# A graph layer kernel on one core: two aggregates queued behind another instruction, and the wait for the last stores placed behind a branch

## The chip, the cores and the metric

The kernel runs on one core of a Trainium2 chip. The metric is the device time of one execution in microseconds, lower is better. One more execution was recorded by the hardware profiler; all rows below are from it.

## The reference

64 graphs ("batches") of 128 nodes with 128 features are normalised, sent through one layer that uses the edge weights through a filter network, normalised again, and sent through two steps that use the same weights as a matrix:

```python
h = jnp.maximum(_layernorm(x, axis=-1), 0.0)
x = x + _L0_gnn_ref(h, adj, adj, W1, b1, W2, b2, Wa, Wd1, bd1, Wd2, bd2)
h = jnp.maximum(_layernorm(x, axis=-1), 0.0)
x = x + _L1_gnn_ref(h, adj, W, b)

# _L0: for each edge (i, j) with weight e and A = e
g = jnp.exp(coeff * diff * diff)                 # 64 Gaussians of the distance
h = ssp(jnp.einsum('bijg,fg->bijf', g, W1) + b1)
Wf = (jnp.einsum('bijf,gf->bijg', h, W2) + b2) * Am
y = jnp.einsum('bjf,bijf->bif', rf, Wf * Am)
y = ssp(y @ Wd1.T + bd1) @ Wd2.T + bd2
# _L1, twice: h = swish((adj @ h) @ W + b)
```

The adjacency is sparse, about three edges in a hundred beside the diagonal.

## The kernel before

**Tiling.** Each batch's edges are packed into a list of 10 tiles of 128 slots. TensorE expands the node values to the slots with a one-hot matrix Q (`psT<-parts,Q`), ScalarE copies what it expanded into KG, VectorE makes from it the scatter weights Wsc and the edge values, and three steps later TensorE makes the filters (`psT<-wT,hid`), VectorE the messages, and TensorE adds these up per node in psY.

**Staging.** The program is written out by hand for each engine as one queue of `NB + 8 = 72` steps, NB = 64 batches, one step a batch. Whatever belongs to pairs of batches (normalisations, dense layers) is done for two batches at once at fixed steps after the pair: the residual and the second normalisation at an even step b for the pair s_e = b − 6 (`E_STEP`), the first step of the second layer at the odd step b − 7, and the second step of the second layer at the even step b for the pair s_2 = b − 8 (`Z2_STEP`). So in one even step two different pairs are at work. A semaphore orders each producer and consumer; every engine works through its own queue in order.

**What the change touches on VectorE.** `even_step` issues, in this order: statistics of the first normalisation for a new pair, the residual x2 (L740), the lists and messages of tiles 0 and 1 (L639, L647), `statistics2(s_e, 0)` (two `bn_stats`, L625), `statistics(f, 1)` (two `bn_aggr` of the new pair, L629), `statistics2(s_e, 1)` (two `bn_aggr` of x2 into mv2, L629 also), `silu(s_2.pair, 2, 0)` (zs, L681: the bias is added to TensorE's product of hnT and the layer's weights, `psM<-cst,hnT`), `sum_out` (yT, L672), and tiles 2 and 3.

**Who reads what they write.** mv2 goes to GpSimd (`deviations`, L1103, L1104, L1107, L1110: tt2, rs2, nm2), from there to ScalarE's `second_norm` (L989, hs), and from there to TensorE's `neighbours(s_e, 1)`, the last thing but one in its step. GpSimd goes on with `centred` for a new pair (L1117 to L1126), `split_adjacency` (L1094, L1096) and the result of the pair s_2 (L1164). zs goes to ScalarE (zabs L925, zexp L927, zln L930, after its copy KG of tiles 2 and 3) and then to VectorE's zsig (L685). TensorE's transposes of a new adjacency (L418) write the PSUM bank that zs reads, and wait for zs.

**The end.** SyncE starts each pair's store (L314) once the result is written, and waits for the last store of either buffer at L328. With that the first block ends (L1203). All engines meet at its end and then start a second block, a general path for inputs that don't fit the lists. There each engine waits for flag_d, loads the flag into a register (L1239) and branches (L1244 on SyncE, L1271 on TensorE, L1307 on VectorE, L1430 on GpSimd, L1368 on ScalarE) past the general path, as the flag is zero here. The engines meet again at L1237, and the program ends.

Of the kernel before, what the change touches and what calls it, by code (L numbers as in the profile page):

```python
# [77 lines left out]
def wait(eng, sem, count):  # L78

    if count > 0:  # L80
        eng.wait_ge(sem, count)
# [5 lines left out]
def build(nc, x, adj, packed, rows, slots, out):  # L87
    NB = x.shape[0]
# [3 lines left out]
    with ctx:  # L92
# [6 lines left out]
        def sem(name):  # L99
            return ctx.enter_context(nc.semaphore(name))  # L100
# [104 lines left out]
        S = {k: sem(k) for k in names}  # L205
# [16 lines left out]
        def rf_pair(b):  # L222

            return b + 4 if b.p2 == 0 else b + 3
# [8 lines left out]
        def last_pair(o):  # L233

            return o.n == NB - 2

        def steps(eng, step):

            for n in range(NB + 8):
                step(Batch(n))  # L240
# [32 lines left out]
        @block.sync  # L273
        def _(sp):
            def load_x(q):

                wait(sp, S["h1_d"], 2 * q.pair - 2)
                sp.dma_start(xin[q.pp][:, :, :], x[bass.ds(q.n, 2)].rearrange("b n d -> n b d"))\
                  .then_inc(S[f"x_in{q.pp}"], 16)

            def load_adj(q):

                wait(sp, S["adjTp"], q.pair - 1)
                wait(sp, S["maskN_d"], q.pair - 1)
                sp.dma_start(adjin[q.pp][:, :, :], adj[bass.ds(q.n, 2)].rearrange("b n d -> n b d"))\
                  .then_inc(S[f"a_in{q.pp}"], 16)

            def step(b):
                if b.p2 == 0 and (b + 4).within(NB):
                    load_adj(b + 4)  # L290
                if b.p2 == 0 and (b + 6).within(NB):
                    load_x(b + 6)
                if b.p2 == 1 and (b + -3).within(NB):
                    q = b + -3
                    wait(sp, S["xb_d"], q.pair - 1)
                    sp.dma_start(xpost[q.pp][:, :, :], x[bass.ds(q.n, 2)].rearrange("b n d -> n b d"))\
                      .then_inc(S[f"xp_in{q.pp}"], 16)
                m = b + -1
                if m.within(NB):

                    sp.wait_ge(S["erow_d"], m.n + 1)
                    sp.dma_start(e_dram[bass.ds(m.n, 1)].rearrange("b t p -> (b t) p"), erow[m.p2][:, :])\
                      .then_inc(S["e_out"], 16)
                    sp.wait_ge(S["e_out"], 16 * m.n + 16)
                    wait(sp, S["dsq_d"], m.n - 1)
                    for s in range(2):
                        src = e_dram[bass.ds(m.n, 1), s * TILES // 2:(s + 1) * TILES // 2]
                        sp.dma_start(eb[m.p2][s * NG:(s + 1) * NG, :],
                                     src.rearrange("b t p -> b (t p)").to_broadcast((NG, HALF)))\
                          .then_inc(S[f"eb_in{m.p2}"], 16)  # L310
                o = b + -(Z2_STEP + 1)
                if b.p2 == 1 and o.within(NB):
                    sp.wait_ge(S["res_d"], o.pair + 1)
                    sp.dma_start(out[bass.ds(o.n, 2)].rearrange("b n d -> n b d"), res[o.pp][:, :, :])\  # L314
                      .then_inc(S[f"o_out{o.pp}"], 16)

            load_adj(Batch(0))
            sp.dma_start(cst[:, 0:C_W], packed[:, 0:C_W]).then_inc(S["wa_in"], 16)
            load_x(Batch(0))
            sp.dma_start(iota[:, :], slots.to_broadcast((P, T))).then_inc(S["iota_in"], 16)  # L320
            sp.dma_start(cst[:, C_W:C_ALL], packed[:, C_W:C_ALL]).then_inc(S["w_in"], 16)
            load_x(Batch(2))
            load_adj(Batch(2))
            sp.dma_start(row_bc[:, :], rows.to_broadcast((P, R_ALL))).then_inc(S["row_in"], 16)
            load_x(Batch(4))
            steps(sp, step)
            for k in range(2):
                sp.wait_ge(S[f"o_out{k}"], 16 * NB // 4)  # L328

        @block.tensor  # L330
        def _(pe):
# [277 lines left out]
        def _(dve):  # L609
# [64 lines left out]
            def silu(d, n, stage):  # L674

                at = 2 * d + n
                if stage == 0:
                    dve.wait_ge(S["z_p"], at)
                    dve.wait_ge(S["row_in"], 16)
                    wait(dve, S["st_d"], at - 1)  # L680
                    v.tensor_tensor(zs[:, :, :], psA, lb_bc, ALU.add).then_inc(S["zs_d"], 1)  # L681
                if stage == 1:
                    dve.wait_ge(S["zln_d"], at)
                    wait(dve, S["zgate_d"], at - 1)
                    v.scalar_tensor_tensor(zsig[:, :, :], zs[:, :, :], 0.0, zln[:, :, :], ALU.min, ALU.subtract)\  # L685
                     .then_inc(S["zsig_d"], 1)
                if stage == 2:
                    dve.wait_ge(S["zgate_d"], at)
                    wait(dve, S["hn_p2" if n == 1 else "res_d"], d)
                    v.tensor_tensor(hs[n][:, :, :], zs[:, :, :], zgate[:, :, :], ALU.mult).then_inc(S["st_d"], 1)  # L690
# [103 lines left out]
            def even_step(b):  # L794
                f, q, nxt, y = rf_pair(b), prep_pair(b), b + 1, b + -4
                s_e, s_2 = b + -E_STEP, b + -Z2_STEP
                if f.within(NB):
                    statistics(f, 0)
                if s_e.within(NB):
                    residual(s_e)  # L800
                lists_and_messages(b, 0)
                if s_e.within(NB):
                    statistics2(s_e, 0)
                if f.within(NB):
                    statistics(f, 1)
                if s_e.within(NB):
                    statistics2(s_e, 1)
                if s_2.within(NB):
                    silu(s_2.pair, 2, 0)
                if y.within(NB):  # L810
                    sum_out(y)
                lists_and_messages(b, 2)
                if s_2.within(NB):
                    silu(s_2.pair, 2, 1)
                if nxt.within(NB):
                    distances(nxt)
                if q.within(NB):
                    adjacency_out(q.pair)
                lists_and_messages(b, 4)
                if nxt.within(NB):  # L820
                    owners(nxt)
                if q.within(NB):
                    ranks_out(q.pair)
                lists_and_messages(b, 6)
                if s_2.within(NB):
                    silu(s_2.pair, 2, 2)
                    if last_pair(s_2):
                        last_result(s_2)
                if q.within(NB):
                    degrees(q.pair)  # L830
                lists_and_messages(b, 8)
# [405 lines left out]
        with nc.Block() as general:  # L1237
            def needed(eng):
                return eng.value_load(flag[0:1, 0:1], min_val=0, max_val=2 * P)  # L1239

            @general.sync
            def _(sp):
                sp.wait_ge(S["flag_d"], 1)
                with sp.If(needed(sp) > 0):  # L1244
                    with sp.Fori(0, NB) as b:
                        sp.wait_ge(G["out"], 16 * b)
                        settle(sp, S)
                        sp.dma_start(gx, x[bass.ds(b, 1)].rearrange("b n d -> (b n) d")).then_inc(G["x"], 16)
                        sp.dma_start(gadj, adj[bass.ds(b, 1)].rearrange("b n d -> (b n) d"))\
                          .then_inc(G["adj"], 16)  # L1250
                        with sp.Fori(0, NQ) as q:
                            n = b * NQ + q

                            once, head, rows, tail = (len(p.split()) for p in ORDER["dve"])
                            sp.wait_ge(G["dve"], b * (head + NQ * rows + tail) + q * rows + once + head)
                            settle(sp, S)
                            src = adj[bass.ds(b, 1), bass.ds(q * ROWS, ROWS), :].rearrange("b i j -> b (i j)")
                            sp.dma_start(geb, src.to_broadcast((NG, 512))).then_inc(G["eb"], 16)
                        after(sp, "res", b)
                        settle(sp, S)  # L1260
                        sp.dma_start(out[bass.ds(b, 1)].rearrange("b n d -> (b n) d"), res[0][:, 0, :])\
                          .then_inc(G["out"], 16)
                    sp.wait_ge(G["out"], 16 * NB)

            @general.tensor
            def _(pe):
# [205 lines left out]
```

## Time and profile before

| | us |
|---|---|
| median of 3 runs | 779.18 |
| lowest and highest run | 777.05, 779.79 |
| the profiled execution, its own time | 780.13 |
| its span in the trace | 778.4 |
| TensorE busy in the span | 757.0 |
| VectorE, ScalarE, GpSimd busy | 657.0, 646.1, 344.1 |

The span runs from the first to the last instruction in the trace; the time of the execution has 1.7 us more around it. "Idle before" of a row is how long its engine stood still before that instruction, and the name behind the arrow is what ended it. VectorE and ScalarE overlap the end of one instruction with the start of the next by about a tenth of a microsecond, so starts are what to subtract.

### The profile page before, as it was taken

The numbers are of one execution on the slowest core, as the hardware profiler recorded it, in microseconds if no ns is written. First come the engines' busy times: TensorE is split into PE (matmuls) and PEld (weight loads), VectorE is DVE, ScalarE is ACT, GpSimd is POOL, SyncE is SP. The second block draws the span as 40 slices with busy tenths as digits, with TensorE's granted clock in tenths as the row PEclk, the third lists the DMA queues.
The fourth block names the chain that finished last, engine by engine and source line by source line (L and its number), as shares of the span: only waits on it lengthen the run. The fifth ranks groups of instructions, "written<-read, shape, count | busy, mean of one in ns | idle before, by whom it ended". The sixth has DMA issues, their size and how long they took to land.

```text
span 778.4 us, 20913 instructions
## 1 busy us (share of the span) xinstructions
PE 757.0 (97%) x5730; PEld 668.0 (86%) x5730; DVE 657.0 (84%) x2863; ACT 646.1 (83%) x1283; POOL 344.1 (44%) x611
## 2 busy tenths in 40 slices
PE   7799999999999999999999999999999999999995
PEld 7588888898898899889888988989888988998874
DVE  4678888889888889988888888889898888888762
ACT  2677898888889888888888988988888898889863
POOL 5724345534435554443554443455444345522211
PEclk9899999999999999999999999999999999999998
DMA  3112112112212202121210221121122121011200
GB/s 112 55 56 57 38 57 63 47 43 62 64 39 63 63 26 62 63 61 42 62 60 29 63 62 48 53 64 49 40 63 63 39 63 57 27 47 49 57 8 15
DMA packets 47026, 40.68 MB, mean 52 GB/s; under 512 B 4800, under 2 KB 38208, under 8 KB 46912
## 3 DMA queue, kind: packets, MB, share of 16 engines
q1 hardware_dynamic: 46912, 39.35, 17.0%
q8 instruction: 49, 0.80, 0.4%
q14 instruction: 65, 0.53, 0.2%
HBM read 34.81 MB, written 4.52 MB: 51 GB/s over the span
## 4 chain that ended last, share of the span: by engine, by line
PE 93%; ACT 2%; DVE 2%; issue 1%; DMA 1%; POOL 0%; SPq 0%; DVEq 0%; ACTq 0%; POOLq 0%
PE psT L333 43%; PE psY L333 22%; PE psM L333 14%; PE psX L333 11%; PE psX L401 1%; PE psM L418 1%; PE psM L429 1%; DMA eb<-edge_values 0%; DVE msg L647 0%; DMA cst<-in_packed 0%; ACT KG L950 0%; DVE Wsc L639 0%; DVE zs L681 0%; ACT zln L930 0%; ACT hid L904 0%
## 5 line engine op out<-in xcount | busy, mean ns | idle before, releaser
L333 PE MATMUL psT<-parts,Q 128*128 128x384 f32 (+1 forms) x1280 | 266.8, 331 | 6.4 <-DVE Wsc L639 5.4
L950 ACT ACTIVATE KG<-psT 128x512 f32<-128x512 f32 x320 | 188.8, 590 | 67.2 <-PE psT L333 62.7
L639 DVE SCALAR_TENSOR_TENSOR Wsc<-KG,cst,psT 128x128 f32<-128x128 f32 x640 | 195.8, 344 | 29.8 <-ACT KG L950 22.6
L333 PEld LDWEIGHTS psT<-parts,Q 128*128 128x128 f32 x1280 | 191.7, 191 | 11.4 <-DVE Wsc L639 4.0
L333 PE MATMUL psY<-Wsc,msg 128*128 128x128 f32 x1280 | 198.3, 278 | 0.0
L647 DVE SCALAR_TENSOR_TENSOR msg<-psT,eT,KG 128x128 f32<-128x128 f32 x640 | 194.4, 345 | 1.7 <-PE psY L333 1.4
L333 PE MATMUL psT<-wT,hid 128*128 128x128 f32 x1280 | 194.8, 275 | 0.2 <-DVE msg L647 0.2
L333 PEld LDWEIGHTS psY<-Wsc,msg 128*128 128x128 f32 x1280 | 168.2, 192 | 18.1 <-issue 16.3
L333 PEld LDWEIGHTS psT<-wT,hid 128*128 128x128 f32 x1280 | 171.8, 191 | 2.7 <-issue 0.9
L1103 POOL TENSOR_SCALAR tt<-mv 128x2 f32<-128x2 f32 x32 | 7.5, 233 | 276.8 <-DVE mv L629 276.8
L899 ACT ACTIVATE ex<-psX,cst 128x768 f32<-128x768 f32 (+1 forms) x96 | 92.5, 963 | 4.5 <-PE psX L333 4.4
L904 ACT ACTIVATE hid<-ex,half_c 128x768 f32<-128x768 f32 (+1 forms) x96 | 95.8, 998 | 0.0
L333 PE MATMUL psX<-gau,wT 64*128 64x384 f32 (+1 forms) x384 | 95.4, 574 | 0.2 <-issue 0.2
L665 DVE TENSOR_SCALAR Q<-Qdist,oo 128x1280 fp32r<-128x1280 uint16 x64 | 60.8, 949 | 0.0
L1177 POOL TENSOR_TENSOR rfb<-rf,row_bc 128x256 f32<-128x256 f32 x32 | 28.9, 904 | 67.7 <-PE psY L333 67.7
L1122 POOL TENSOR_SCALAR h<-xin,tt 128x128 f32<-128x128 f32 x64 | 53.7, 844 | 3.3 <-PE psM L575 3.3
L967 ACT ACTIVATE dsq<-eb,cst 128x640 f32<-128x640 f32 x64 | 53.3, 832 | 1.1 <-DMA eb<-edge_values 1.1
L639 DVE DVE_READ_ACCUMULATOR Wsc<-KG,cst,psT 128x1 f32 x640 | 53.2, 83 | 0.0
L955 ACT ACTIVATE gau<-dsq 128x640 f32<-128x640 f32 x64 | 47.1, 736 | 0.0
L685 DVE SCALAR_TENSOR_TENSOR zsig<-zs,zln 128x256 f32<-128x256 f32 x64 | 32.7, 511 | 11.5 <-ACT zln L930 11.4
L333 PEld LDWEIGHTS psX<-gau,wT 64*128 64x128 f32 x384 | 29.1, 186 | 14.2 <-issue 6.6
L333 PE MATMUL psM<-cst,hnT 128*128 128x128 f32 x256 | 39.4, 276 | 1.4 <-DVE x L740 0.8
(102 smaller groups left out, 1167.3 us busy)
## 6 DMA issues: line engine op xcount, KB each, us to landing
eb<-edge_values SPq DMA_DIRECT2D x128, 160.0 KB, 3.1
adjin<-in_adj SPq DMA_DIRECT2D x32, 128.0 KB, 3.1
xin<-in_x SPq DMA_DIRECT2D x32, 128.0 KB, 3.0
xpost<-in_x SPq DMA_DIRECT2D x32, 128.0 KB, 2.9
out<-res SPq DMA_DIRECT2D x32, 128.0 KB, 2.9
edge_values<-erow SPq DMA_DIRECT2D x64, 5.0 KB
iota<-in_slots SPq DMA_DIRECT2D x1, 320.0 KB, 5.2
cst<-in_packed SPq DMA_DIRECT2D x1, 320.0 KB, 5.9
```

The costliest lines, as they stand in the source:

```text
L333: return nc.tensor.matmul(o, a, b, start=start, stop=stop)
L639: v.scalar_tensor_tensor(Wsc[b.p4][:, t * P:(t + 1) * P], KG[b.p4][:, t, 0, :], tcol[:, t:t + 1], psT[:, bank(b, t), 1, :], ALU.is_equal, ...
L647: v.scalar_tensor_tensor(msg[:, u % 5, :], psT[:, bank(b, t), 3, :], eT[e.p4][:, e_column(u):e_column(u) + 1], KG[e.p4][:, u, 1, :], ALU.m ...
L665: v.tensor_scalar(Q[m.p2][:, :], Qdist[:, :].bitcast(U16), begin, end, ALU.add, ALU.is_lt)\
L685: v.scalar_tensor_tensor(zsig[:, :, :], zs[:, :, :], 0.0, zln[:, :, :], ALU.min, ALU.subtract)\
L899: a(ex[:, :, 0:(stop - start) * P], psX[:, :, 0:(stop - start) * P], ACT.Exp, bias=b1c)\
L904: a(hid[:, :, start * P:stop * P], ex[:, :, 0:(stop - start) * P], ACT.Ln, bias=half_c[:, :], scale=0.5).then_inc(S["hid_d"], 1)
L950: a(KG[b.p4][:, t - 1:t + 1, :, :], psT[:, k:k + 2, 0:3:2, :], ACT.Copy).then_inc(S["gc_d"], 1)
L955: a(gau[:, f.p2, :], dsq[:, :], ACT.Exp, scale=COEFF).then_inc(S["gau_d"], 1)
L967: a(dsq[:, :], eb[m.p2][:, :], ACT.Square, bias=neg_off).then_inc(S["dsq_d"], 1)
L1122: g.tensor_scalar(h1[:, k, :], xin[f.pp][:, k, :], tt1[:, 1, k:k + 1], 0.0, ALU.add, ALU.max)\
L1177: g.tensor_tensor(rfb[r.pp][:, :, :], rf[r.pp][:, :, :], b2_bc, ALU.mult)\
```

## The change

VectorE's two `bn_aggr` of the second normalisation stay ahead of zs for the last pair alone (step 68, where the pair s_e is batches 62 and 63). In the other even steps they come behind zs. In step 6 there is no zs yet, and nothing changes; so the order differs in the 30 even steps from 8 to 66. The two waits of SyncE for the last stores are taken out of the first block and put in the second: ahead of the general path's loop if that is taken, and else at the end of SyncE's part, behind the load of the flag and the branch.

```diff
             steps(sp, step)
-            for k in range(2):
-                sp.wait_ge(S[f"o_out{k}"], 16 * NB // 4)
...
-                if s_e.within(NB):
+                if last_pair(s_e):
                     statistics2(s_e, 1)
                 if s_2.within(NB):
                     silu(s_2.pair, 2, 0)
+                if s_e.within(NB) and not last_pair(s_e):
+                    statistics2(s_e, 1)
                 if y.within(NB):
                     sum_out(y)
...
             def _(sp):
+                def stored():
+                    for k in range(2):
+                        sp.wait_ge(S[f"o_out{k}"], 16 * NB // 4)
+
                 sp.wait_ge(S["flag_d"], 1)
                 with sp.If(needed(sp) > 0):
+                    stored()
                     with sp.Fori(0, NB) as b:
...
                     sp.wait_ge(G["out"], 16 * NB)
+                stored()
```

## Rows read from the trace of the kernel before

**Rows 1.** Busy time by engine over the span, from the page.

```profile
PE 757.0 (97%) x5730; PEld 668.0 (86%) x5730; DVE 657.0 (84%) x2863; ACT 646.1 (83%) x1283; POOL 344.1 (44%) x611
```

**Rows 2.** Busy time by stretch: its length, then each engine's busy time with instructions.

```profile
93.10:367.40 274.30, 274.26 (x2067) 243.28 (x2066) 243.78 (x1069) 240.30 (x481) 129.26 (x228) 1.00 0.18 54
...
367.40:390.60 23.20, 23.04 (x174) 20.24 (x173) 20.42 (x90) 19.99 (x41) 11.15 (x19) 1.00 0.18 53
...
436.30:687.40 251.10, 251.10 (x1894) 222.97 (x1894) 223.17 (x977) 220.24 (x441) 118.78 (x209) 1.00 0.17 52
...
759.60:774.50 14.90, 9.32 (x126) 8.55 (x126) 5.37 (x15) 6.69 (x16) 2.03 (x5) 1.00 0.04 10
```

**Rows 3.** Timeline of VectorE in an ordinary even step: start, duration, instruction, idle before.

```profile
415.33 0.43 DVE L629 BATCH_NORM_AGGREGATE mv<-bn 128x2 f32<-128x6 f32 x4
415.68 0.42 DVE L681 TENSOR_TENSOR zs<-psM,row_bc 128x256 f32<-128x256 f32 x1
416.02 0.28 DVE L672 COPY yT<-psY 128x128 f32<-128x128 f32 x1
...
417.57 0.42 DVE L685 SCALAR_TENSOR_TENSOR zsig<-zs,zln 128x256 f32<-128x256 f32 x1 [0.22 <-ACT zln L930]
```

**Rows 4.** Timeline of the other engines in the same even step.

```profile
414.36 0.61 PE L333 MATMUL psM<-cst,hnT 128*128 128x128 f32 x4
...
415.51 0.60 ACT L950 ACTIVATE KG<-psT 128x512 f32<-128x512 f32 x1 [0.91 <-PE psT L333]
...
417.23 0.20 POOL L1110 TENSOR_TENSOR nm<-tt,rs 128x2 f32<-128x2 f32 x1
...
417.92 0.87 ACT L989 ACTIVATE hs<-x,nm,rs 128x128 f32<-128x128 f32 x2
...
420.49 0.60 ACT L950 ACTIVATE KG<-psT 128x512 f32<-128x512 f32 x1 [0.70 <-PE psT L333]
...
422.68 0.74 POOL L1164 TENSOR_TENSOR res<-x,hs 128x256 f32<-128x256 f32 x1 [0.90 <-DVE hs L690]
```

**Rows 5.** Timeline of the one even step in which zs ran late.

```profile
369.98 0.42 DVE L681 TENSOR_TENSOR zs<-psM,row_bc 128x256 f32<-128x256 f32 x1 [0.26 <-issue]
...
370.55 0.41 PE L418 MATMUL psM<-cst,adjin 128*128 128x128 f32 x2 [0.16 <-DVE zs L681]
```

**Rows 6.** Timeline of step 66, where lists and expansions have ended.

```profile
747.41 0.68 PE L333 MATMUL psM<-cst,hnT 128*128 128x128 f32 x4 [0.16 <-DVE x L740]
...
748.28 0.25 DVE L629 BATCH_NORM_AGGREGATE mv<-bn 128x2 f32<-128x6 f32 x2
...
748.44 0.42 DVE L681 TENSOR_TENSOR zs<-psM,row_bc 128x256 f32<-128x256 f32 x1
...
750.33 0.42 DVE L685 SCALAR_TENSOR_TENSOR zsig<-zs,zln 128x256 f32<-128x256 f32 x1 [0.50 <-ACT zln L930]
...
751.43 0.68 PE L333 MATMUL psT<-wT,hid 128*128 128x128 f32 x4 [0.23 <-DVE msg L647]
```

**Rows 7.** SyncE's last store, then the sequencers' instructions by line: durations in ns, first start.

```profile
774.56 0.37 SPq L314 DMA_DIRECT2D out<-res  x1
...
L328 SPq EVENT_SEMAPHORE  x1: 17/17/17, 776.4 to 776.4; - x1
...
L1203 SPq DRAIN  x1: 7/7/7, 776.6 to 776.6; - x1
...
L1239 SPq TENSOR_LOAD <-flag x1: 478/478/478, 776.9 to 776.9; - x1
...
L1244 SPq COMPARE_BRANCH  x1: 50/50/50, 777.7 to 777.7; - x1
...
L1237 PEldq DRAIN  x1: 13/13/13, 778.1 to 778.1; - x1
...
L1237 PEldq EVENT_SEMAPHORE  x1: 51/51/51, 778.3 to 778.3; - x1
```

**Rows 8.** All 32 stores: from issue to landing.

```profile
DMA to landing us min/median/max: 1.8/2.9/4.4
```

## The prediction

> **What bounds the kernel now.** I read the engines' busy time first. TensorE works 757.0 of 778.4 us, VectorE about 100 us less [rows 1]. That is an average, so the next view is the busy time by stretch. From 93 to 367 us, and again from 436 to 687 us, TensorE is busy for the whole stretch: 274.26 of 274.30 and 251.10 of 251.10 us [rows 2]. VectorE fills 223 of the latter 251 us. The reader is to see that in the middle an edit on VectorE can give back only what TensorE waits for, and that it waits for nothing. It can take time, if something of TensorE's comes late. The last 15 us before the final result are another stage: 9.32 us of TensorE's work in 14.90 us [rows 2], a chain of short dependent instructions, where every tenth on the chain counts. Behind the last result, at 774.5 us, lie 3.9 us in which no engine computes.
>
> Then the timelines, one for each place where the edits act: an ordinary even step [rows 3, 4], the one even step that went otherwise [rows 5], step 66, where lists and expansions have ended [rows 6], and the last sequencer instructions [rows 7].
>
> **The aggregates in the 29 ordinary steps (8 to 64).** Nothing is added or removed; the four aggregates of such a step take 0.35 us from start to start (415.33 to 415.68), so two take 0.18 us, and zs takes 0.34 us until yT starts (415.68 to 416.02) [rows 3]. So zs moves forward by 0.18 us, to 415.50, and the two aggregates of the second normalisation move back by 0.34 us. yT and all behind it stay where they are. Is zs's input there? Its product ends at 414.97 (414.36 and 0.61) [rows 4], 0.53 us before the new place, so zs doesn't hold the queue up.
>
> What does zs gain by it? ScalarE takes zabs behind the copy KG, which starts at 415.51 and ends at 416.11 [rows 4], when the old zs had just ended (416.10, rows 3 say 415.68 and 0.42). The engine overlaps neighbours by a tenth, so ScalarE wins about 0.1 us. That goes into a hole of 0.70 us that it has ahead of its next copy, where it waits for TensorE [rows 4]. VectorE's zsig now waits 0.22 us for zln [rows 3] and would wait half of that; VectorE is not the bound either. TensorE's transposes follow zs without having waited for it, in all but one of these steps. I cost the gain at nothing. Bound from below: 0.
>
> That bound has one exception: in the one late step zs came 0.35 us late behind an unexplained gap of VectorE's queue, TensorE waited 0.16 us by the view for zs [rows 5], and the stretch of that pair took 23.20 us with TensorE busy for 23.04 [rows 2]. The eleven pairs from 436 to 687 us took 251.1 / 11 = 22.8 us each [rows 2], so this one lost 0.4 us. With zs 0.18 us earlier such a slip costs about half. It came once in this execution, so this is worth 0.2 us at most, and I count 0.
>
> What does the delay of the aggregates cost? GpSimd's deviations start when the second aggregate has ended. nm ends at 417.43 (417.23 and 0.20) and would end at 417.77; ScalarE takes the second normalisation at 417.92 [rows 4]. The cover is 0.15 us, or nearly nothing if ScalarE is really 0.1 us early. If that cover is gone, ScalarE's next work comes later by the difference, and the hole of 0.70 us ahead of the next copy takes it [rows 4]. So the loss begins where the aggregates move by more than 0.15 + 0.70 = 0.85 us; they move by 0.34. Behind the deviations GpSimd's queue holds the centred features, the split of the adjacency and the result of the other pair, each 0.34 us later. The result waits 0.90 us for VectorE [rows 4]: there the delay ends, and no later store starts later. Cost: 0, with a bound above of 30 × 0.05 = 1.5 us, if ScalarE's hole should be smaller in some steps than in the row.
>
> **Step 66.** Here TensorE has holes. zs starts at 748.44 behind the aggregates, which start at 748.28 and had to wait for the statistics; its product ended at 748.09 (747.41 and 0.68) [rows 6]. Moved ahead, zs can start at 748.14 to 748.28, so 0.16 to 0.3 us earlier. It is on the path: zsig waits 0.50 us for zln, the messages behind zsig wait with it, and TensorE waits 0.23 us for the messages [rows 6]. All 0.23 us can come back, since zsig's wait and what is behind it shrink by up to 0.3 us. From there to the last result the chain is unbroken, so the gain stays. The other way, the second normalisation comes 0.2 us later there, with time to spare before TensorE needs it. I take 0.2 us, bounds 0 and 0.3.
>
> **The end.** The store is issued at 774.56 and takes SyncE 0.37 us, to 774.93. The wait for it is passed at 776.4, SyncE reaches the end of the block at 776.6, loads the flag from 776.9 to 777.4, has taken the branch at 777.75, and all end at 778.35 after TensorE, the last one to arrive, at 778.1 [rows 7]. So from SyncE's arrival at 776.6 the ending takes 1.75 us, and none of it needs the store. In the changed kernel SyncE goes on from the store at once. Between passing its wait and arriving it took 0.2 us, so it arrives at about 774.93 + 0.17 = 775.1. VectorE, whose result the store carries, had nothing left to do by then. All moves forward by 1.5 us: SyncE's branch ends at 776.25, TensorE arrives at 776.6. SyncE then waits for the landing, which stays at 776.4, and arrives at 776.5 to 776.6 itself. The end is at 778.35 − 1.5 = 776.85. The landing and TensorE's branch are then late together, so this is nearly all the edit can give: the landing at 776.4 and the 0.3 to 0.5 us behind it allow no end before 776.8. If SyncE's two waits and the arrival take 0.1 us more than that, the gain is 1.4. Bound from below: 0, if the meeting of the engines or the load of the flag is held back while a store is under way; no row shows either with a store in flight.
>
> The Trainium skill speaks of the landing (DMA: Bandwidth & Descriptors, "Anatomy of one DMA"): a transfer has a fixed cost of about 2.0 us, mostly the receipt for the last byte, that nothing shortens. This store's 1.8 us is the smallest of 32 with a median of 2.9 [rows 8], so the trace agrees in size, and spreads wider. By the page's 2.0 us the landing would be at 776.6 and the gain an estimated 1.3 us in place of 1.5.
>
> By the rows alone: the gain is in fact bound to the landing. A store that lands after 2.9 us would end both kernels later, and the edit would then still take 1.5 us off, since before the whole ending stands behind the landing and after only its last 0.3 to 0.5 us.
>
> **The sum.** 0 + 0.2 + 1.5 = 1.7 us. The span goes from 778.4 to 776.7, the profiled execution's own time from 780.13 to 778.4. The median of the runs was 1 us below that execution: 779.18 − 1.7 = 777.5 us. That is 0.2%. About 0.5%, or 3.9 us, is what a measurement of this kernel can tell from no change; the three runs themselves spread over 2.7 us.
>
> **The rivals.**
>
> *The ending isn't shortened.* SyncE's arrival, the meeting or the load waits for the store all the same, and only step 66 gains: 779.18 − 0.2 = 779.0 us. For it: no row shows these with a store in flight. Against it: SyncE's drain took 7 ns [rows 7], and it issues stores and loads one behind another throughout. Chance 0.14.
>
> *The early zs shortens every step.* 29 × 0.18 = 5.2 us, and 1.7 more: 772.3 us. For it: zsig waits for zln and zs for nothing but its place in the queue. Against it: TensorE's 251.10 us of 251.10 [rows 2]; it would have to be waiting in a way that the view shows as work. Chance 0.04.
>
> *Slower: the aggregates wait behind zs for TensorE's product.* Now zs holds what is behind it if the product isn't there, and the second normalisation hangs on it: aggregates, GpSimd's four instructions, ScalarE, in that order. It decides where the aggregates come over 0.85 us later than now in most steps: zs has to wait over 0.5 us, the product to end 1.0 us later than it does. At 1.2 us it costs (1.2 − 0.85) × 30 = 10.5 us, less 1.7: 788.0 us. Against it: the product is ready 0.53 us early [rows 3, 4], and TensorE's order is untouched. Chance 0.03.
>
> **How the numbers follow.** The forecast, both gains as summed, has 0.77; 0.02 are left for anything else. Faster by over 0.5% is only the second rival and some of the rest: 0.05. Slower is the third and a little: 0.03. Within: 0.92. The range takes the forecast and the first rival with the spread of the runs, 2.1 us down and 0.6 up from the median: 777.5 − 2.1 = 775.4 to 779.0 + 0.6 = 779.6.
>
> **What would show it.** In the trace after: VectorE's zs right behind two aggregates and ahead of two more, 0.18 us earlier against the residual; nm 0.34 us later and ScalarE's L989 where it was or up to 0.1 us earlier; TensorE's stretches as full as before and a pair in 22.8 us. In step 66 TensorE's wait of 0.23 us for the messages gone. At the end, the flag's load at about 775.3, before the landing, and the span's end 2.3 us behind the last store's issue instead of 3.8. Wrong would be: the load still behind the landing, TensorE idle ahead of `psM<-adjT,hs` in ordinary steps, or pairs longer than 22.9 us.

## The result, and the profile after

The changed kernel takes 772.81 us (median of 9 runs, 772.18 to 775.67). The kernel before took 778.82 us in the same rounds (9 runs, 777.01 to 780.52). The ratio is 0.9935, 95% interval 0.9917 to 0.9954: 0.65% faster, by 6.0 us in the medians. I had forecast 1.7 us and a range from 775.4; the result lies below it.

The page's line of the engines' busy time after, which answers to [rows 1]:

```profile
PE 751.0 (97%) x5730; PEld 666.0 (86%) x5730; DVE 662.2 (86%) x2863; ACT 646.2 (84%) x1283; POOL 355.8 (46%) x611
```

Three stretches after, each with its length, then busy time and instructions by engine, as in [rows 2]. They are cut at residuals (x2, L738): that of the second pair of batches is at 90.61, of the 28th at 681.72, of the last at 753.64.

```profile
90.61:681.72 591.11, 591.06 (x4474) 527.25 (x4473) 533.21 (x2312) 520.52 (x1041) 292.31 (x494) 1.00 0.18 53
681.72:753.64 71.92, 70.19 (x542) 61.37 (x540) 56.49 (x231) 57.98 (x114) 16.95 (x36) 1.00 0.12 38
753.64:770.98 17.34, 9.32 (x126) 8.54 (x126) 5.40 (x15) 6.70 (x16) 2.04 (x5) 0.89 0.06 17
```

The kernel before, cut at the same three residuals:

```profile
93.10:687.43 594.33, 594.13 (x4474) 527.06 (x4473) 527.97 (x2313) 520.59 (x1041) 280.70 (x494) 1.00 0.18 53
687.43:759.59 72.16, 70.36 (x542) 61.34 (x540) 56.27 (x230) 57.99 (x114) 16.61 (x36) 1.00 0.13 37
759.59:778.35 18.76, 9.32 (x126) 8.55 (x126) 5.41 (x15) 6.69 (x16) 2.03 (x5) 0.90 0.05 15
```

The reader is to see two things. The 26 pairs in the middle became 3.2 us shorter, the stretch of four pairs with step 66 in it 0.25, the ending 1.42: 4.9 us. And TensorE has the same 4474 instructions and is "busy" all through on both sides, for 594.13 us and for 591.06. Its busy time held waits.

The two profiled spans differ by 7.4 us, which is 2.5 more. That lies ahead of the first pair, in the clock that TensorE was granted (the column behind the engines):

```profile
0.00:70.80 70.80, 60.90 (x424) 51.19 (x425) 48.21 (x220) 42.32 (x78) 34.63 (x58) 0.95 0.24 70
```

The same stretch in the kernel after:

```profile
0.00:68.32 68.32, 58.18 (x424) 48.97 (x425) 47.98 (x221) 42.52 (x78) 34.41 (x58) 1.00 0.26 73
```

Within its first 34 us the execution before was twice granted the lower of the two levels, 1.2 instead of 2.4 GHz, the one after never. It isn't the edits': in the experiments the first residual comes between 67.3 and 70.4 us, late where that stretch was granted a clock of 0.95 (70.4 us, with the new order alone) and early where it was granted 1.00 (68.2 us, with the stores alone). So the lowest runs compare the kernels best, 777.01 and 772.18, 4.8 us, and the pairs of the trace better still. The last 1.1 us of the medians' 6.0 is probably how often each kernel's start was slowed: in the changed kernel's nine runs the mean granted clock is 0.997 or 0.998 in the five of up to 772.8 us, and 0.992 to 0.994 in the four from 774.0 us.

**Where the middle gained.** Here is an ordinary even step of the kernel before once more, with rows of VectorE and TensorE that I had not used:

```profile
417.92 0.55 DVE L657 TENSOR_SCALAR Qdist<-iota,oo 128x1280 int16<-128x1280 f16 x1
...
418.38 0.42 DVE L697 COPY adjT<-psM 128x256 f32<-128x256 f32 x1
...
418.43 0.61 PE L333 MATMUL psY<-Wsc,msg 128*128 128x128 f32 x4
418.94 0.27 PE L333 MATMUL psM<-upper,maskN 128*128 128x128 bf16 x2
419.13 0.53 PE L333 MATMUL psT<-parts,Q 128*128 128x384 f32 x2
```

The residual of this step is at 413.41. `psM<-upper,maskN` are the ranks, running counts of the edges, and TensorE writes them into the PSUM bank that adjT is copied out of, so they wait for that copy. The same step of the changed kernel, with its residual at 409.01 (VectorE's and TensorE's line numbers are 2 less):

```profile
410.93 0.23 DVE L627 BATCH_NORM_AGGREGATE mv<-bn 128x2 f32<-128x6 f32 x2
411.08 0.40 DVE L679 TENSOR_TENSOR zs<-psM,row_bc 128x256 f32<-128x256 f32 x1
...
411.38 0.24 DVE L627 BATCH_NORM_AGGREGATE mv<-bn 128x2 f32<-128x6 f32 x2
411.59 0.41 ACT L925 ACTIVATE zabs<-zs 128x256 f32<-128x256 f32 x1
...
413.03 0.43 DVE L683 SCALAR_TENSOR_TENSOR zsig<-zs,zln 128x256 f32<-128x256 f32 x1
413.09 0.41 POOL L1110 TENSOR_TENSOR nm<-tt,rs 128x2 f32<-128x2 f32 x1
413.37 0.55 DVE L655 TENSOR_SCALAR Qdist<-iota,oo 128x1280 int16<-128x1280 f16 x1
...
413.54 0.88 ACT L989 ACTIVATE hs<-x,nm,rs 128x128 f32<-128x128 f32 x2
413.83 0.42 DVE L695 COPY adjT<-psM 128x256 f32<-128x256 f32 x1
...
414.02 0.61 PE L331 MATMUL psY<-Wsc,msg 128*128 128x128 f32 x4
414.46 0.28 PE L331 MATMUL psM<-upper,maskN 128*128 128x128 bf16 x2
414.58 0.71 PE L331 MATMUL psT<-parts,Q 128*128 128x384 f32 x3
```

Read starts, not ends. Four psY matmuls take 0.44 us from their first start to the next group after (414.02 to 414.46), and before 0.51 (418.43 to 418.94). From the ranks to the next expansion it was 0.19 us, and is 0.12 now. That is 0.14 us which TensorE stood still, under rows whose durations run 0.16 us beyond the next start and so show no hole. (This pair took 22.90 us and now takes 22.75; by the medians of the 26 pairs the two distances went from 0.52 and 0.13 to 0.45 and 0.09.) It waited for VectorE's copy adjT: 418.38 + 0.42 = 418.80, and the ranks at 418.94. That copy stood in VectorE's queue behind Qdist, that behind zsig, and zsig waited for zln. Measured from the residual, zs starts 2.07 us on instead of 2.27, zsig 4.02 instead of 4.16, adjT 4.82 instead of 4.97, the ranks 5.45 instead of 5.53. A median pair takes 22.73 us, before 22.83. The Trainium skill says it of TensorE's rows (Perfetto Trace Analysis, "Tensor Engine Instruction"): the end that the profiler reports is worked out from the instruction's size, not observed. The two traces agree: 3 us of waiting had been counted as work. Another pair, between the seventh and the eighth residual, took 22.97 us in both traces and 22.72 with adjT copied ahead (below): there ScalarE's zabs comes late (2.86 us behind the residual) even with an early zs, and adjT passes it on.

In one pair the kernel before lost 0.4 us more, behind a gap of VectorE's queue ahead of zs [rows 5]. The same pair took 22.74 us after. The gap of 0.26 us no longer stands ahead of zs; why it is gone stays open.

**Steps 64 and 66.** The stretch with step 66 hides a gain and a loss. From the residual of step 66 to the next it is 12.75 us before and 12.44 after, 0.31 less. The row before TensorE's wait for the messages [rows 6], in the kernel before:

```profile
750.59 0.61 PE L333 MATMUL psY<-Wsc,msg 128*128 128x128 f32 x4
```

The same two groups after:

```profile
744.94 0.61 PE L331 MATMUL psY<-Wsc,msg 128*128 128x128 f32 x4
745.47 0.68 PE L331 MATMUL psT<-wT,hid 128*128 128x128 f32 x4
```

They start 0.53 us apart instead of 0.84, and the wait is no longer shown. But from the residual of step 64 to that of step 66 it is 16.37 us instead of 16.22, 0.15 more. In that step (residual at 724.82) ScalarE stands waiting for nm, and TensorE further on for messages:

```profile
728.52 0.88 ACT L989 ACTIVATE hs<-x,nm,rs 128x128 f32<-128x128 f32 x2 [0.55 <-POOL nm L1110]
...
731.89 0.68 PE L331 MATMUL psT<-wT,hid 128*128 128x128 f32 x4 [0.32 <-DVE msg L645]
```

Before, ScalarE's normalisation started 3.37 us behind this residual, without a wait; now it starts at 3.70. Behind it in ScalarE's queue, zgate comes 0.35 us later too (5.48 instead of 5.13), VectorE's hs waits for zgate, and the messages stand behind hs. So here the later aggregates did cost TensorE something. The kernel with the order alone shows the same two lengths, 16.38 and 12.45 us. The first of the four pairs in the stretch, still an ordinary one, gained 0.09, and the second nothing.

**The end**, rows of the sequencers after, as [rows 7] before:

```profile
768.61 0.37 SPq L314 DMA_DIRECT2D out<-res  x1
...
L1203 SPq DRAIN  x1: 123/123/123, 769.0 to 769.0; - x1
...
L1239 SPq TENSOR_LOAD <-flag x1: 564/564/564, 769.4 to 769.4; - x1
...
L1245 SPq EVENT_SEMAPHORE  x1: 17/17/17, 770.5 to 770.5; - x1
...
L1237 PEldq DRAIN  x1: 13/13/13, 770.6 to 770.6; - x1
...
L1237 PEldq EVENT_SEMAPHORE  x1: 51/51/51, 770.9 to 770.9; - x1
```

SyncE meets the others and loads the flag while the store is under way, and passes the wait for the store at 770.5, 1.9 us behind its issue. From issue to end it is 2.4 us instead of 3.8.

### The profile page after: what moved, and what is told of

It reads as the page before. It is cut to its first block, busy times and chain, and to the rows that moved or that the text cites. A ratio compares the mean times of both kernels' runs of the same rounds, so it can differ in the third digit from the quotient of the medians.

```text
span 771.0 us, 20913 instructions
## 1 busy us (share of the span) xinstructions
PE 751.0 (97%) x5730; PEld 666.0 (86%) x5730; DVE 662.2 (86%) x2863; ACT 646.2 (84%) x1283; POOL 355.8 (46%) x611
## 4 chain that ended last, share of the span: by engine, by line
PE 92%; issue 2%; ACT 2%; DVE 2%; DMA 1%; POOL 1%; SPq 0%; DVEq 0%; POOLq 0%; ACTq 0%
PE psT L331 42%; PE psY L331 21%; PE psM L331 14%; PE psX L331 11%; PE psX L399 1%; PE psM L416 1%; PE psM L427 1%; DMA eb<-edge_values 0%; DVE Wsc L637 0%; DMA cst<-in_packed 0%; ACT KG L950 0%; DVE msg L645 0%; ACT ex L899 0%; ACT dsq L967 0%; DMA edge_values<-erow 0%
## 5 line engine op out<-in xcount | busy, mean ns | idle before, releaser
L1122 POOL TENSOR_SCALAR h<-xin,tt 128x128 f32<-128x128 f32 x64 | 62.0, 975 | 2.4 <-PE psM L573 2.4
```

Of the source, the lines that this page charges most:

```text
L1122: g.tensor_scalar(h1[:, k, :], xin[f.pp][:, k, :], tt1[:, 1, k:k + 1], 0.0, ALU.add, ALU.max)\
```

## The experiments

Medians come with their own runs of the kernel before: 778.49 us (16 runs) for the first four, 777.15 us (7 runs) for the others. As the start of a run varies by some 3 us, the verdicts rest on the trace: pairs 2 to 27 together (594.33 us before, 591.11 after), and the time behind the last residual (18.76 and 17.34).

**The order alone.**

```diff
-                if s_e.within(NB):
+                if last_pair(s_e):
                     statistics2(s_e, 1)
                 if s_2.within(NB):
                     silu(s_2.pair, 2, 0)
+                if s_e.within(NB) and not last_pair(s_e):
+                    statistics2(s_e, 1)
```

> The new order of the aggregates alone, stores awaited as before. Compared are pairs: the time from one residual x2 on VectorE to the next, 22.83 us before and 22.73 after in the two traces. Theory A: the steady gain is all the order's, through zs, ScalarE's zln, zsig and the copy adjT to TensorE's ranks. Pairs take 22.73 us, step 66 gives 0.25 us, the 18.76 us behind the last residual stay: about 3.5 us less than before, 775.3 us. Rival B: the stores' edit moves code or phases and is behind the steady gain too. Pairs take 22.83 us and the time is within 0.5 us of before.

Measured: ratio 0.9965 (0.9945 to 0.9985), median 776.46 us, lowest 774.03. The pairs took 591.36 us, the stretch with step 66 71.92, the ending 18.76:

```profile
92.64:684.00 591.36, 591.32 (x4474) 527.35 (x4473) 533.42 (x2312) 521.02 (x1041) 292.52 (x494) 1.00 0.18 53
684.00:755.92 71.92, 70.20 (x542) 61.36 (x540) 56.51 (x231) 58.01 (x114) 17.00 (x36) 1.00 0.14 38
755.92:774.68 18.76, 9.32 (x126) 8.54 (x126) 5.40 (x15) 6.70 (x16) 2.04 (x5) 0.86 0.05 15
```

The whole gain of the middle is the order's.

**The stores alone.**

```diff
             steps(sp, step)
-            for k in range(2):
-                sp.wait_ge(S[f"o_out{k}"], 16 * NB // 4)
...
+                stored()
```

> The waits for the stores behind the branch alone, old order. Theory A: pairs stay at 22.83 us, the stretch from the last residual to the end shrinks from 18.76 to 17.35 us, 1.4 us less than before, 777.4 us. Rival B: pairs take 22.73 us, some 4.7 us less than before, 774.1 us.

Measured: ratio 0.9979 (0.9962 to 0.9997), median 777.02 us. Pairs 594.56 us, ending 17.34:

```profile
90.48:685.03 594.55, 594.19 (x4474) 527.12 (x4473) 528.13 (x2312) 520.65 (x1041) 280.74 (x494) 1.00 0.18 53
...
757.18:774.52 17.34, 9.32 (x126) 8.55 (x126) 5.40 (x15) 6.69 (x16) 2.03 (x5) 0.85 0.06 17
```

This edit gives the 1.4 us of the ending and nothing else. The two edits add up: 3.0 + 0.25 + 1.4.

**The kernel before with the copy adjT ahead of zsig.**

```diff
+                if q.within(NB):
+                    adjacency_out(q.pair)
                 if s_2.within(NB):
                     silu(s_2.pair, 2, 1)
                 if nxt.within(NB):
                     distances(nxt)
-                if q.within(NB):
-                    adjacency_out(q.pair)
```

> The kernel before with one other edit: VectorE copies adjT ahead of zsig and Qdist in the even steps; aggregates and zs stay in their old places. Theory A (path over adjT to TensorE's ranks): the copy no longer waits for zln, TensorE takes the ranks 0.08 us earlier against the residual, and pairs take 22.72 us: some 3 us less than before, 775.8 us, though zs is as late as ever. Rival C (zs frees the PSUM bank earlier for the transposes, and that is the gain): zs and the transposes are where they were, pairs stay at 22.83 us, no gain. Rival D (later aggregates keep GpSimd out of VectorE's or TensorE's way): no gain either.

Measured: ratio 0.9934 (0.991 to 0.9958), median 774.06 us. The pairs took 591.09 us, the median pair 22.72, with zs 2.26 us behind the residual as ever and the ranks at 5.46 instead of 5.53. The stretch of the pairs:

```profile
90.11:681.20 591.09, 590.93 (x4474) 525.77 (x4473) 528.60 (x2312) 520.97 (x1041) 290.58 (x494) 1.00 0.18 53
```

And one of its even steps, the timeline of VectorE and TensorE (residual at 408.54):

```profile
410.80 0.42 DVE L681 TENSOR_TENSOR zs<-psM,row_bc 128x256 f32<-128x256 f32 x1
...
412.39 0.41 DVE L697 COPY adjT<-psM 128x256 f32<-128x256 f32 x1
...
412.72 0.42 DVE L685 SCALAR_TENSOR_TENSOR zsig<-zs,zln 128x256 f32<-128x256 f32 x1
...
413.55 0.61 PE L333 MATMUL psY<-Wsc,msg 128*128 128x128 f32 x4
414.00 0.27 PE L333 MATMUL psM<-upper,maskN 128*128 128x128 bf16 x2
414.08 0.71 PE L333 MATMUL psT<-parts,Q 128*128 128x384 f32 x3
```

So the gain doesn't need an early zs at all. What TensorE waited for was adjT, and in the ordinary pairs the aggregates' place acted only through it, as the next experiment confirms. The transposes, and GpSimd's nm, are where they were against the residual, and are ruled out as its cause. (The late pair lost its 0.4 us here too; there zs itself is late for the transposes.)

**Both together.** The same edit in the changed kernel.

> The changed kernel with adjT copied ahead of zsig and Qdist as well. Theory A: both edits take away the same wait, so together they give no more than either: pairs at 22.72 us as in the changed kernel, 772.8 us. Rivals C and D: two different gains, or one and none; if the copy's place should give 0.1 us a pair by itself and the aggregates theirs, pairs take 22.61 us and the time is 769.6 us.

Measured: ratio 0.992 (0.9897 to 0.9943), median 773.41 us; pairs 591.06 us, 22.73 each, ending 17.34. No more than either. One wait, taken away once.

**zs later instead of earlier.** The kernel before with yT copied ahead of zs in the steps up to 62.

```diff
+                if y.within(NB) and b.n < NB:
+                    sum_out(y)
                 if s_2.within(NB):
                     silu(s_2.pair, 2, 0)
-                if y.within(NB):
+                if y.within(NB) and b.n >= NB:
                     sum_out(y)
```

> The kernel before with zs made later instead of earlier: VectorE copies yT ahead of zs in the steps up to 62, aggregates in their old place. yT must wait for its last messages, so zs starts 0.4 us later than before (2.67 us behind the residual instead of 2.27). Theory A (zs is on the path, one for one): TensorE now waits for zs at the transposes already, and a pair takes 0.3 to 0.4 us more, about 23.2 us; 29 such pairs, some 10 us more than before, 789 us. Rival E (my prediction's: the hole of 0.70 us of ScalarE and VectorE's slack cover it): pairs stay under 22.9 us.

Measured: ratio 1.0192 (1.0162 to 1.0222), median 792.46 us. zs came at 2.68 instead of 2.27 us, 0.41 later, and a median pair took 23.39 us, 0.56 more. TensorE's new wait, from the view of waits (in total, how often, the longest):

```profile
PE psM L418 <- DVE zs L681: 6.0, 27, 0.3
```

Dearer than one for one: the transposes start 0.39 us later, and at the ranks another 0.15 us is lost, since adjT comes later than they do. By the view the transposes waited 6.0 / 27 = 0.22 us a pair; by the starts it is 0.39, again the ends that run over.

**dsp behind the lists.** In the changed kernel I looked for groups of TensorE that start later than the one ahead accounts for, and found one more:

```profile
543.12 0.61 PE L331 MATMUL psY<-Wsc,msg 128*128 128x128 f32 x4
543.65 0.83 PE L331 MATMUL psT<-parts,Q 128*128 128x384 f32 x4
```

0.53 us, where two such groups are 0.36 us apart elsewhere in the same trace (365.41 to 365.77). Ahead of it VectorE holds lists and messages up behind dsp:

```profile
542.02 0.43 DVE L729 SCALAR_TENSOR_TENSOR dsp<-ds,dln 128x256 f32<-128x256 f32 x1 [0.41 <-ACT dln L918]
```

```diff
-                if s_d.within(NB):
-                    softplus(s_d.pair)
                 lists_and_messages(b, 6)
+                if s_d.within(NB):
+                    softplus(s_d.pair)
```

> The changed kernel with VectorE's dsp, which waits 0.4 us for ScalarE's dln at the head of the queue, moved behind the lists and messages of tiles 6 and 7 in the odd steps. Theory A in general form: whatever waits at the head of VectorE's queue, while TensorE's next expansion waits for messages behind it, is paid by TensorE. In the trace after, TensorE starts the last expansion of the odd step 0.19 us behind the matmul ahead of it, where 0.03 us is its step elsewhere: so 0.16 us a pair come back, pairs take 22.57 us, some 4.5 us less than the changed kernel, 768.3 us. Rival F: TensorE was busy all through by the busy view, and the gain of the change was all there was; pairs stay at 22.73 us.

Measured: ratio 0.9901 (0.9878 to 0.9925), median 770.03 us, lowest 769.13. Pairs 587.87 us, 22.60 each. The two groups are now 0.37 us apart:

```profile
541.81 0.61 PE L331 MATMUL psY<-Wsc,msg 128*128 128x128 f32 x4
542.18 0.83 PE L331 MATMUL psT<-parts,Q 128*128 128x384 f32 x4
```

The gain is 0.13 us a pair of the 0.16 expected. The other 0.03 went at the ranks: from them to the next expansion it is 0.12 us again in the median pair, where the changed kernel has 0.09, and adjT comes 4.89 us behind the residual instead of 4.82.

**dsp behind the lists, and adjT ahead.**

> The same move of dsp with adjT copied ahead of zsig too. Theory A: dsp's gain is another wait than adjT's, so it comes on top in full, and adjT's copy adds nothing: pairs at 22.57 us, 768.5 us, equal to the kernel with dsp alone.

Measured: ratio 0.9891 (0.9864 to 0.9918), median 768.44 us, lowest 767.47. Pairs 587.08 us, 22.58 each, so adjT's place is worth 0.02 us more here, where I had expected nothing. It is the fastest kernel of the study: its lowest run is 4.7 us below the changed kernel's lowest.

**The aggregates later still.** The changed kernel with the second pair of aggregates behind the lists and messages of tiles 2 and 3.

```diff
-                if s_e.within(NB) and not last_pair(s_e):
-                    statistics2(s_e, 1)
                 if y.within(NB):
                     sum_out(y)
                 lists_and_messages(b, 2)
+                if s_e.within(NB) and not last_pair(s_e):
+                    statistics2(s_e, 1)
```

> The changed kernel with the two aggregates of the second normalisation later still, behind the lists and messages of tiles 2 and 3 (steps 8 to 66): 1.5 us behind their place in the changed kernel. Here the prediction's limit is tried: up to 0.85 us of delay was to be free, and 1.8 us against the kernel before to cost (1.8 - 0.85), so pairs of some 23.6 us and 25 us more. Theory A with the holes of this trace: ScalarE takes the normalisation 1.2 to 1.5 us later, which takes up its hole, and its copy of tiles 6 and 7 comes up to 0.6 us later; TensorE needs only what VectorE makes from that copy, an expansion further on. Pairs take 22.7 to 23.1 us.

Measured: ratio 1.0314 (1.0283 to 1.0345), median 801.99 us. A pair takes 23.63 us, 0.90 more than the changed kernel's. Two rows of the view of waits (in total, how often, the longest):

```profile
ACT hs L989 <- POOL nm L1110: 49.7, 31, 1.9
...
PE psT L331 <- DVE msg L645: 16.7, 32, 0.9
```

ScalarE's timeline in one such step (residual at 542.01):

```profile
548.06 0.88 ACT L989 ACTIVATE hs<-x,nm,rs 128x128 f32<-128x128 f32 x2 [1.59 <-POOL nm L1110]
548.84 1.10 ACT L899 ACTIVATE ex<-psX,cst 128x1024 f32<-128x1024 f32 x1
549.84 0.58 ACT L950 ACTIVATE KG<-psT 128x512 f32<-128x512 f32 x1
```

ScalarE waits for nm, so its copy KG of tiles 6 and 7 is late (7.83 us behind the residual instead of 6.91), VectorE's lists and messages behind it are late, and TensorE waits for these. So the prediction's limit was right in size for an ordinary step, 23.6 us forecast, and it tells against my own smaller guess of 22.7 to 23.1. TensorE has no spare time behind that copy. This tries one delay beyond the limit; that a delay just under 0.85 us is free was not tried.

## Why the prediction was wrong, point by point

**The step that failed** is "What does zs gain by it?", where I costed the gain at nothing. I followed zs to zsig and stopped: "VectorE is not the bound either". Behind zsig in VectorE's queue stand Qdist and adjT, and TensorE waited for adjT in every ordinary even step. This term of the sum was worth 3.2 us instead of 0 (3.0 in the kernel with the order alone): 22.83 to 22.73 us a pair, and the one late pair. That is shown from three sides: the order alone gives it, the copy ahead of zsig gives it with zs in its old place, and both give it once.

**Why I believed it.** I took TensorE's busy time of 251.10 us in 251.10 [rows 2] for the absence of waits. The rows can't say that. A matmul of 128 columns stands in the view with 275 ns, while the next starts 112 ns later, so a wait of up to 0.16 us between two of them leaves no hole. I did not subtract the starts.

**ScalarE's gain** was about right in size, 0.14 us where I had 0.1: zabs starts 2.58 us behind the residual instead of 2.72. But it didn't end in the hole of 0.70 us. It has two ways out, and I followed ScalarE's own queue to its end only; the other leads over zln to VectorE.

**zs by 0.18 us** was right (0.20). **The delay of the aggregates** was right for the ordinary steps up to 62, in its outcome more than in its size: nm starts 0.26 us later against the residual, where I had 0.34, and ends 0.47 us later, as it took 0.41 us and not 0.20. So hardly anything remained of the cover of 0.15 us that I had left between nm and ScalarE's normalisation; the normalisation starts 0.02 us later, and this costs nothing. In step 64 it was wrong. I had put 8 to 64 down as one kind of step and read one of them. In 64 ScalarE took the normalisation at 3.37 us instead of 4.51, right behind zln, with no cover ahead of it and no hole of 0.70 us behind it, and 0.15 us were lost. The limit of 0.85 us was tried by one longer delay, which cost about what the limit says.

**The late pair** I had counted as 0 with 0.2 at most; it gave the whole 0.4, since the gap itself was gone and not only half covered.

**Step 66**: 0.2 us forecast with 0.3 as its bound, 0.31 measured from its residual to the next, and 0.30 by the order alone. Of this, step 64 took 0.15 back. **The end**: 1.5 forecast, 1.42 measured, with the mechanism as told: SyncE's drain didn't wait for the store, and the flag was loaded at 769.4, ahead of the landing. The Trainium skill's fixed 2.0 us (DMA: Bandwidth & Descriptors, "Anatomy of one DMA") are a fit for transfers on GpSimd's path, and this store is SyncE's; it landed 1.9 us behind its issue, and the gain came out between the 1.3 estimated from the page and the 1.5 from the rows.

**The rivals.** "The early zs shortens every step" gave 772.3 us and is near the result, but not by its own mechanism: it set the whole 0.18 us against each step, and 0.10 came. That its 772.3 us lies 0.5 us from the measured 772.81 is luck: 1.1 us of the measured gain is not in the traces' middle or end at all. I had held its only support, zsig's wait, to be worth nothing. "The ending isn't shortened" is refuted by the stores alone. The slower rival's condition, a zs that waits for its product, did not occur; its chain from aggregates over ScalarE to TensorE is real, and showed in step 64 and when the aggregates went further back.

**The range** was built on a spread of the runs and on a bound of zero for the very step that failed. The row that I had for its other end was zsig's wait: 0.22 us, thirty times.

## What to carry to other kernels

Whether the bounding engine waits is read from starts: subtract one group's start from the next and compare it with the same two groups elsewhere. An instruction that waits at the head of an in-order queue charges its wait to everything behind it, so follow a gain down the queue until the next instruction that the bounding engine needs, not only to the consumer that the edit names. Then it may be cheaper to move that one: one copy moved ahead of the waiting instruction gave in the middle what the new order gave. And steps that look alike in the program need not be alike in the trace: a cover read in one step has to be looked up in the first and last of its kind too.

## What the runs showed of the hardware that was not expected

- SyncE's drain at the end of the block took 123 ns with a store under way and 7 ns without, its load of the flag 564 ns and 478 ns. Neither waited for the landing.
- GpSimd's 64 `h` took 975 ns each on average in the changed kernel, 956 to 1019 in four others with the new order, 844 to 853 in four with the old one, and 729 with the aggregates later still, by the profile pages' groups. In the ordinary step shown above the two take 2.00 us from start to start of what follows (414.27 to 416.27), before 1.68 (418.06 to 419.74). Why is open: that GpSimd and VectorE slow each other down is not shown. GpSimd's total, 344 us before and 356 after, does not follow the order alone, as it is 354 with only adjT ahead. Of ScalarE's waits for GpSimd's nm two are new, in steps 64 and 66, 1.1 us together.
- One pair loses some 0.4 us at the same place in the kernel before, with the stores alone, and with adjT ahead: a gap on VectorE that no row explains. What it is stays open. No such loss shows in the six kernels in which zs stands ahead of the second pair of aggregates, nor in the one with yT ahead of zs.
